# Sums of a routed layer, a layer norm and the preparation of an attention layer made one stage

**Profiler page.** The page is one execution under the profiler, slowest core; times in us unless marked ns, Lnnn a source line. Parts: engine busy times, 40 slices in busy tenths (PEclk is TensorE's granted clock), DMA queues, the critical chain, the costliest instruction groups (busy, mean ns, idle before and its releaser), DMA issues. The chain is left out here.

```text
span 2313.2 us, 39678 instructions
## 1 busy us (share of the span) xinstructions
PE 1937.6 (84%) x12924; PEld 1554.7 (67%) x12925; DVE 1496.9 (65%) x2888; ACT 1179.9 (51%) x2351; POOL 370.1 (16%) x411
## 2 busy tenths in 40 slices
PE   3888888986959849847999699847999996999998
PEld 2445555545945439843489599826988894888887
DVE  7998774336674446664146765468999997455554
ACT  0457884115441128731055577525675554656675
POOL 1000000001300027732012277500000000010010
PEclk9999998997979969978999799967999997999999
DMA  1134556201022126654300555423233221000001
GB/s 55 69 137 189 220 227 237 92 1 42 1 109 99 64 71 188 180 161 164 104 6 19 172 165 171 127 70 114 75 96 110 80 77 28 15 15 15 27 14 45
DMA packets 129402, 222.71 MB, mean 96 GB/s; under 512 B 18717, under 2 KB 93469, under 8 KB 129107
## 3 DMA queue, kind: packets, MB, share of 16 engines
q1 hardware_dynamic: 119111, 192.61, 24.3%
q0 software_dynamic: 10128, 27.93, 4.0%
HBM read 146.26 MB, written 74.24 MB: 95 GB/s over the span
## 5 line engine op out<-in xcount | busy, mean ns | idle before, releaser
L2966 DVE SCALAR_TENSOR_TENSOR att_masked<-dinv_row,att_thr,x_feat 128x512 fp32r<-128x512 f32 x400 | 275.9, 748 | 5.7 <-PE att_ps L3123 1.1
L3123 PE MATMUL att_ps<-att_xl_parts,att_masked 128*128 128x260 f32 x1600 | 237.8, 290 | 18.9 <-DVE att_masked L2966 14.6
L3123 PEld LDWEIGHTS att_ps<-att_xl_parts,att_masked 128*128 128x128 f32 x1600 | 209.3, 190 | 33.7 <-DVE att_masked L2966 20.5
L933 PE MATMUL g_ps<-g_at,g_y 128*128 128x512 f16 x936 | 207.0, 382 | 4.2 <-DVE x_feat L1060 4.2
L2517 DVE TENSOR_TENSOR e_h_low<-a3o_tok,e_h_high 128x512 fp32r<-128x512 f32 (+1 forms) x160 | 113.3, 713 | 146.1 <-ACT e_h_high L2224 146.0
L511 DVE TENSOR_TENSOR hot_key<-o_tok,dinv_row x240 | 202.0, 842 | 0.0
L559 PE MATMUL count_ps<-hot_key,hot_lo 128*128 x960 | 178.6, 311 | 18.5 <-DVE hot_key L511 14.5
L2048 PE MATMUL e_yps<-e_w_high,e_h_high 128*128 128x256 f32 (+1 forms) x640 | 183.9, 287 | 6.4 <-issue 4.0
L2048 PE MATMUL e_yps<-e_w_high,e_h_low 128*128 128x256 f32 (+1 forms) x640 | 182.2, 285 | 0.0
L2048 PE MATMUL e_yps<-e_w_low,e_h_high 128*128 128x256 f32 (+1 forms) x640 | 182.1, 285 | 0.0
L2223 ACT ACTIVATE a3o_tok<-e_hps,e_b 128x512 f32<-128x512 f32 (+1 forms) x160 | 123.1, 769 | 113.6 <-PE e_hps L2024 64.7
(11 more groups left out here) (573 smaller groups left out, 4941.3 us busy)
## 6 DMA issues: line engine op xcount, KB each, us to landing
g_at<-counts_t_high SPq DMA_DIRECT2D x12, 2560.0 KB, 11.8
x_feat<-counts_high SPq DMA_DIRECT2D x40, 640.0 KB, 4.5
e_w_in<-in_L_ffn_W SPq DMA_DIRECT2D x30, 512.0 KB, 3.7
e_w_in<-in_L_ffn_expert_w SPq DMA_DIRECT2D x56, 256.0 KB, 3.9
counts_t_high<-turn_high SPq DMA_DIRECT2D x20, 640.0 KB, 4.6
counts_t_low<-turn_low SPq DMA_DIRECT2D x20, 640.0 KB, 5.7
counts_high<-count_row SPq DMA_DIRECT2D x20, 640.0 KB, 3.0
counts_low<-count_row SPq DMA_DIRECT2D x20, 640.0 KB, 4.1
```

The costliest lines, as they stand in the source:

```text
L933: pe.matmul(ps[:, k, :], y2[:, part, s, k * P:(k + 1) * P], columns(b, s), start=(s == 0 and part == 0), stop=False, skip_group_check=True)
L2966: dve.scalar_tensor_tensor(S[:, n % RING, :], EL[:, it % 2, u - 1, :], thr[:, t, h:h + 1], A[:, t, :], ALU.is_gt, ALU.mult).then_inc(maske ...
L3123: mm = pe.matmul(ps[:, n % 2 * TB + q, 0:PW], side[:, q * P:(q + 1) * P], moving, start=(t == 0), stop=(t == NT - 1))
```

**Starting point.**

| what | value |
|---|---|
| time, median of 3 (lowest to highest) | 2314.85 us (2311.81 to 2316.05) |
| the profiled execution: its own time, its span | 2314.94 us, 2313.2 us |
| busy: TensorE, VectorE, ScalarE, GpSimd | 84%, 65%, 51%, 16% of the span |
| last store of the routed layer waited for; first read of `pair_y` issued | 1497.99 us |
| `bias` of the attention issued; VectorE's first use of it | 1540.63 us; 1544.09 us |
| TensorE idle ahead of the norm's transposes | 39.4 us |
| granted clock of TensorE, 1500 to 1520, 1540 to 1560, 1560 to 1580 us | 0.50, 0.92, 0.59 |
| moved by DMA, 1500 to 1520 us | 246 GB/s |

**Reference program.**

```
...
# routed layer: each row goes through the two experts with the highest logits (8 experts, width 512)
    x = x + _L2_ffn_ref(_layernorm(x)[None], ...)[0]
# attention: 4 heads of 64
    def _L3_gnn_ref(h, W, Wl, Wr, b, edge_index):
        x = h @ W                                   # 256 -> 64
        el, er = x @ Wl.T, x @ Wr.T
        e = exp(leaky_relu(el[src] + er[dst], 0.2))
        w = e / max(segment_sum(e, src), 1e-12)[src]
        heads = [segment_sum(w[:, h] * x[dst], src) for h in range(4)]
        return elu(stack(heads) + b)
    x = x + _L3_gnn_ref(_layernorm(x), ...)
...
```

**Modification.** The routed layer no longer forms its sums; its weights are kept in `late_w`. The norm phase is gone. The attention's first block of instructions loads all pairs of rows into a tile of their own (`att_pairs`, 38 tiles, the last two in `att_acc`) without slots, forms the sums and the statistics in groups of 8, 8 and 4 tiles, and ScalarE, instead of VectorE, scales the rows, into the same tile. TensorE transposes and projects block by block. All `spare_rows` matmuls come behind the last block. The projection matrices are loaded behind the second pair of tiles, and `bias` behind all of them. Each engine's order in the new stage:

```diff
+        with nc.sbuf_tensor("att_pairs", [P, 2 * NT - 2, D], F32) as pairs, nc.Block() as block:
             @block.sync
             def _(sp):
+                for b2 in range(HB):
+                    whole = min(2, N // P - b2 * 2)
+                    for u in range(2):
+                        row = u * NP + b2 * 2 * P
+                        sp.dma_start(pair_rows(u, b2)[:, 0:whole, :],
+                                     m.pair_y[row:row + whole * P, :].rearrange("(t p) d -> p t d", p=P)).then_inc(got[b2], 16)
...
+                    if b2 == 1:
+                        for tile, src, *narrow in mats:
+                            sp.dma_start(tile, src, allow_slow_non_contiguous=bool(narrow)).then_inc(mats_in, 16)
                 sp.dma_start(bias[:, :], b.partition_broadcast(P)).then_inc(w_in, 16)
                 sp.wait_ge(xl_mm, NB)
...
             def _(pe):
...
+                def turn(c):
+                    pe.wait_ge(normed, (c + 1) * TB)
+                    for k in range(DK):
+                        if c:
+                            pe.wait_ge(turned_out, (c - 1) * DK + k + 1)
+                        for q in range(TB):
+                            mm = pe.transpose(ps[:, TURN_BANKS[k], q * P:(q + 1) * P], pairs[:, c * TB + q, k * P:(k + 1) * P],
+                                              m.ident[:, :])
+                        mm.then_inc(turned, 1)
+
+                for c in range(NB):
+                    turn(c)
+                    if c == 0:
+                        pe.wait_ge(mats_in, 48)
                     if c >= 2:
+                        pe.wait_ge(xl_out, c - 1)
+                    pe.wait_ge(turned_out, (c + 1) * DK)
+                    for k in range(DK):
+                        mm = pe.matmul(ps[0:DO, c % 2, :], w_sb[:, k, :], m.xT[:, k, c * BLK:(c + 1) * BLK],
+                                       start=(k == 0), stop=(k == DK - 1))
+                    mm.then_inc(xl_mm, 1)
+                    pe.wait_ge(xl_out, c + 1)
+                    to_tokens(c)
+                    if c:
+                        pe.wait_ge(el_out, c)
+                    pe.matmul(ps[0:H, 3, :], wlr[:, 0, :], xlT[:, c * BLK:(c + 1) * BLK], start=True, stop=True).then_inc(el_mm, 1)
+                pe.wait_ge(picked, 1)
+                for c in range(NB):
+                    mm = spare_rows(c)
+                mm.then_inc(spare_mm, 1)
...
             def _(act):
-                act.activation(pen[:, 0:1], m.ones[:, 0:1], ACT.Exp).then_inc(table_in, 1)
-                for c in range(NB):
+                def rows_out(c):
                     cut = slice(c * BLK, (c + 1) * BLK)
                     act.wait_ge(xl_mm, c + 1)
                     act.activation(xlT[:, cut], ps[0:DO, c % 2, :], ACT.Copy).then_inc(xl_out, 1)
                     act.wait_ge(el_mm, c + 1)
-                    act.activation(el_row[:, cut], ps[0:H, 2 + c % 2, :], ACT.Copy).then_inc(el_out, 1)
+                    act.activation(el_row[:, cut], ps[0:H, 3, :], ACT.Copy).then_inc(el_out, 1)
+
+                act.activation(dummy[:, 0:1], m.ones[:, 0:1], ACT.Sqrt)
+                for c in range(NB):
+                    if c:
+                        rows_out(c - 1)
+                    for g, (lo, hi) in enumerate(GROUPS):
+                        if lo * 2 == c * TB:
+                            act.wait_ge(scored, g + 1)
+                            act.activation(var[:, lo * 2:hi * 2], var[:, lo * 2:hi * 2], ACT.Sqrt).then_inc(stat_root, 1)
+                            act.wait_ge(rooted, g + 1)
+                    for t in range(c * TB, (c + 1) * TB):
+                        act.activation(pairs[:, t, :], m.x[:, t, :], ACT.Identity, bias=off[:, t:t + 1],
+                                       scale=tmp[:, t:t + 1]).then_inc(normed, 1)
+                    for k in range(DK):
+                        act.wait_ge(turned, c * DK + k + 1)
+                        act.activation(m.xT[:, k, c * BLK:(c + 1) * BLK], ps[:, TURN_BANKS[k], :], ACT.Copy).then_inc(turned_out, 1)
+                rows_out(NB - 1)
...
             def _(dve):
...
                 dve.wait_ge(w_in, 16)
                 own.step(dve.tensor_scalar(bias[:, :], bias[:, :], 1.0, None, ALU.subtract))
...
+                def sums(b2):
+                    dve.wait_ge(got[b2], 64 if b2 == HB - 1 else 32)
+                    for u in range(2):
+                        for t in (b2 * 2, b2 * 2 + 1):
+                            R = first if t == NT - 1 else P
+                            own.step(dve.scalar_tensor_tensor(m.x[0:R, t, :], pair_rows(u, b2)[0:R, t % 2, :], m.late_w[0:R, u, t:t + 1],
+                                                              m.x[0:R, t, :], ALU.mult, ALU.add))
+                        dve.wait_ge(own_sem, own.n)
+                    for t in (b2 * 2, b2 * 2 + 1):
+                        own.step(dve.bn_stats(m.tail_st[:, t, :], m.x[:, t, :]))
...
+                for g, (lo, hi) in enumerate(GROUPS):
+                    for b2 in range(lo, hi):
+                        sums(b2)
+                        if g and b2 == lo:
+                            scales(g - 1)
+                            if g == 2:
+                                place(0)
+                                place(1)
+                    spread(g)
+                scales(len(GROUPS) - 1)
+                for c in range(2, NB):
+                    place(c)
```

More of the change, by code:

```diff
@@ L1209, in phase_routed @@
     r.pair_y = nc.dram_tensor(f"{name}_pair_y", (PAIRS + NPT * P, D), F32, kind="Internal").ap()
+    m.pair_y = r.pair_y
     def load_weights(sp, b, i):
@@ L1218, in phase_routed @@
         sb = lambda n, shape, dt=F32: ctx.enter_context(nc.sbuf_tensor(f"{name}_{n}", shape, dt))
-        pair_w = sb("pair_w", [P, 2, NT])
+        pair_w = m.late_w if r.late else sb("pair_w", [P, 2, NT])
         r.get_i, r.put_i = sb("get_i", [P, NPT], I32), sb("put_i", [P, NPT], I32)
@@ L1554, in _ @@
                     sp.wait_ge(y_put[u], 16 * RT * len(range(u, NBK, YB)))
-                for b in range(HB):
+                for b in range(0 if r.late else HB):
                     whole = min(2, N // P - b * 2)
@@ L2711, in tail_root, with phase_attention @@
     act.activation(var, var, ACT.Sqrt).then_inc(root, 1)
-def phase_attention(nc, m, b):
+def phase_attention(nc, m, b, mats):
     H = HEADS
@@ L2733, in phase_attention @@
     weighted, high_done = sem("att_weighted"), sem("att_high")
-    table_in = sem("att_table_in")
+    mats_in, scored, stat_root, rooted, normed, turned, turned_out = (
+        sem(f"att_{n}") for n in ("mats_in", "scored", "stat_root", "rooted", "normed", "turned", "turned_out"))
+    HB = NT // 2
+    got = [sem(f"att_got{i}") for i in range(HB)]
+    GROUPS = ((0, 4), (4, 8), (8, 10))
     late_made, late_high, late_low = sem("att_late_made"), sem("att_late_high"), sem("att_late_low")
@@ L2751, in phase_attention @@
         acc = sb("acc", [P, 2 * TB * (GRP + 1) * PW])
[L2752 to L2756, removed]
+        xe, dummy = sb("xe", [P, NT, H + DA]), sb("dummy", [P, 1])
         neg = m.dinv_row[:, 2 * GRP * BLK:2 * GRP * BLK + TB * GRP * DO].rearrange("p (q h d) -> p q h d", q=TB, h=GRP)
-        rs = sb("rs", [P, 2, TB, GRP])
         ps = ctx.enter_context(nc.psum_tensor("att_ps", [P, 8, BLK], F32))
@@ L2763, in phase_attention @@
         A = m.xT[:, :, :].rearrange("p k n -> p (k n)").bitcast(F16).rearrange("p (t n) -> p t n", t=NT)
+        mean, var, tmp, off = (w_f[:, :, :].rearrange("p t h -> p (t h)")[:, i * NT:(i + 1) * NT] for i in range(4))
         xlT = acc[0:DO, 0:NP]
@@ L2768, in phase_attention, with pair_rows @@
         spare_no = acc[:, 2 * NP:2 * NP + P]
+        TURN_BANKS = (2, 7)
+        last_pair = acc[:, 2 * TB * (GRP + 1) * PW - 2 * D:].rearrange("p (t d) -> p t d", t=2)
+        def pair_rows(u, b2):
+            return last_pair if u and b2 == HB - 1 else pairs[:, u * NT + b2 * 2:u * NT + b2 * 2 + 2, :]
         el = acc[:, 2 * NP + P:2 * NP + P + NT * H].rearrange("p (t h) -> p t h", t=NT)
@@ L2795, in counts @@
                          ).then_inc(a_in[i], 16)
-        with nc.Block() as block:
+        with nc.sbuf_tensor("att_pairs", [P, 2 * NT - 2, D], F32) as pairs, nc.Block() as block:
             @block.sync
             def _(sp):
+                for b2 in range(HB):
[4 more added lines that the diff above has]
+                                     m.pair_y[row:row + whole * P, :].rearrange("(t p) d -> p t d", p=P)).then_inc(got[b2], 16)
+                        if whole < 2:
+                            row += whole * P
+                            sp.dma_start(pair_rows(u, b2)[0:first, whole, :], m.pair_y[row:row + first, :]).then_inc(got[b2], 16)
+                    if b2 == 1:
+                        for tile, src, *narrow in mats:
+                            sp.dma_start(tile, src, allow_slow_non_contiguous=bool(narrow)).then_inc(mats_in, 16)
```

(36 more changed lines are left out.)

**Estimate beforehand.** The path from first pair read to first mask was taken to bound it: late bias, sums near 1517, block 0 at 1532, five 11 us blocks, last rows 1585 against 1565.6, plus 3 us spare rows: +22, 2337 us (2318 to 2349).

**After the run.** The kernel now needs 2.1% more time.

The kernel takes 2361.3 us after the change (median of 4 runs, 2360.3 to 2364.7), against 2313.3 us before (now the median of 4 runs, timed in the same rounds): a ratio of 1.0212, 95% interval 1.0198 to 1.0227, so 2.1% slower, 48 us. The profiled execution took 2361.77 us with a span of 2360.0 us.

What follows compares the result with a forecast made beforehand.

Steps and rivals of the forecast that it cites:

- both named mechanisms: VectorE's first sum waits for the bias load behind all pair loads; each block becomes a serial chain, taken as 11 us.
- Two terms of the sum: First issue of the pair reads at about 1499 us; five blocks of 11 us, from 1532 to near 1587 us.
- the first read at about 1499 us: SyncE's first issue of the pair loads in the new stage: at about 1499 us, against 1497.99 before.
- 11 us a block: Serial chain of ScalarE and TensorE per block: 9.4 us at full clock, about 13 at half, taken as 11.
- the wait for the bias: Bias behind 5.1 MB of pairs in SyncE's queue lands 16 to 20 us after first issue; sums start near 1517.
- the start of block 0 and the end: Five groups of sums and statistics and the factors put block 0 at about 1532; spare-row matmuls at the end add 3 us.
- The case for faster: Bias lands at once, block 0 starts at 1518, 8.5 us a block: about 2311 us; faster given 12%.

**Why the prediction was right in direction and missed in size.**

**What it said.** A load placed behind all others holds VectorE's first sum, the blocks are a serial chain of about 11 us each, and the kernel goes from 2315 to 2337 us, at most 2349 us. It took 2361.3 us. The direction and both named mechanisms were right. Two terms of the sum were too small, the time of the first read by 10.6 us and the five blocks by 12.2 us, which is nearly the whole miss of 24.3 us.

**The main cause.** The change made ScalarE copy out one block's rows before it scales the next, so that scaling, turning, projection and copies of all five blocks stand in one row, with TensorE at half clock nearly throughout: with the scaling and turning moved one block ahead, and nothing else changed, the kernel took 2334.2 us instead of 2361.3 us, which takes back 27.1 of the 48 us. The second cause is the order of the loads: with the small bias load issued first the kernel took 2350.3 us, 11.0 us less, and with both edits 2316.7 us, 44.6 us less. The third is the later first read, told next; it stays in all these kernels.

**Step that failed: the first read at about 1499 us.** The prediction moved it by 1 us from the 1497.99 us of the kernel before, and gave no reason for so little: it put the meeting of the engines behind the routed layer at about that. The first read of the stored rows went out at 1509.58 us, 14.8 us behind VectorE's last routed result instead of 4.65 us. The kernel before had such a meeting as well, but behind the sums, where GpSimd had over 20 us to come to rest unseen. With only a drain of GpSimd put ahead of the first read, and no meeting, the kernel before read 9.0 us later and took 2321.1 us. The hint was in the old trace: 2.4 us passed from GpSimd's last store (1495.58 us) to the first read, with no meeting in between, and the meeting behind the sums, which took 1.3 us, had no indirect stores just ahead of it.

**Term that was mis-sized: 11 us a block.** From the first scaling to the last block's rows 53 us were forecast and 65.2 us measured. The scalings of the blocks start at 1543.60, 1555.60, 1570.01, 1583.83 and 1598.27 us, 13.7 us apart in the mean. The prediction had 9.4 us at full and 13 us at half clock, and took 11, in between. Its own terms do not give these two: 4.05, 1.3, four times 0.55 and 1.6 us add up to 9.15 us before anything overlaps, and with TensorE's part doubled to 14.5 us. And there was little of a middle: the granted clock was 0.53 from 1540 to 1600 us. Only the first block, whose heads' matmuls ran at full clock, was short, at 12.0 us; the next three took 13.8 to 14.4 us. With idle matmuls in the gaps the clock was 0.86, the blocks were 11.2 us apart and the kernel took 2345.8 us, so more work for TensorE raised its clock. The gaps between its matmuls in a block (2.64, 0.78 and 0.68 us) are not the whole reason, though: in the kernel before, TensorE was also granted 0.50 from 1565.60 to 1571.20 us, while it was busy all the time. What lowers the clock there stays open. The four scalings of a block took 2.06 us and not 1.6 us.

The Trainium skill, "TensorE: Matmul & The Clock Gate", section "HAM oscillation — how this bites in real kernels", tells of a kernel whose groups of matmuls are shorter than the waits between them: the clock falls back in each wait, and every group starts at the slow clock. The trace agrees in part. The last two matmuls of the first block's heads took 1.02 us, at full clock, and behind the wait of 2.64 us the next transposes took 1.97 us, where they took 1.09 us at full clock in the kernel that works a block ahead. But here the work of a block is longer than its waits, and it stayed at half clock all the same.

**Right: the wait for the bias.** It was to land 18 us behind the first read, because 5.1 MB lie ahead of it; it was used 19.9 us behind it. The DMA engines were full for nearly all of that time, as this window after the change shows (share of the DMA engines 0.99, 302 GB/s):

```profile
1512.00:1528.00 16.00, 0.00 (x0) 0.00 (x0) 0.82 (x3) 0.00 (x0) 0.00 (x0) 0.50 0.99 302
```

SyncE's issuing alone also took 13.9 us for the 22 loads of pairs and 3 of matrices ahead of the bias (1509.58 to 1523.51 us), but it was done before the data was. From its own issue the bias took 5.95 us until VectorE used it, where it took 3.93 us when issued first. The Trainium skill, "DMA: Bandwidth & Descriptors", section "Queues, rings and completion order", says that each DMA engine takes the descriptors of a ring in order. By that rule the small load had to stand behind the pairs, and the trace agrees: VectorE had it at 1529.46 us, 1.5 us behind the end of that window.

**Right: the start of block 0 and the end.** From the first sum to the first scaling, 15 us were forecast and 14.0 us measured. The spare-row matmuls behind the last block were to cost 3 us, and the last stretch grew by 3.4 us.

**The other side.** The case for faster needed the bias at once, and 8.5 us a block. With both mended, the projections came 6.5 us apart in the mean and the kernel still took 2316.7 us, 0.1 to 0.3% above before: the 15.3 us that the overlap gives back are used up by the first read, 10.6 us later, by a first pair that is waited for 1.5 us longer and by an end that is 4.0 us longer.

**What to carry to other kernels.**

When a phase boundary is moved or two phases are joined, look at what the boundary was hiding, and price it where it will stand: here a meeting of the engines that took 1.3 us behind the sums put the first read off by 9 to 10 us ahead of them, as GpSimd had to come to rest behind its indirect stores. When work is walked by blocks over several engines, let each engine start the next block before it finishes this one; otherwise the pipeline is a row of waits, and TensorE pays a second time by its clock. And when loads go out through one queue, put the ones that are waited for first at its head, small ones above all: here a load of 32 KB behind 5.2 MB kept VectorE waiting for 16.64 us, and issued first 0.69 us.

**What the runs showed of the hardware.**

- GpSimd came to rest about 9 us after SyncE had seen the same indirect stores landed: SyncE's first read stood 4.65 us behind VectorE's last result when it waited for the stores only, and 13.65 us when it also waited for GpSimd's drain.
- TensorE stayed at half clock in a block of which it was busy 70% (9.70 of 13.80 us), with its gaps at 2.64, 0.78 and 0.68 us; in the kernel that works a block ahead it ran at full clock from the second to the fourth projection, with gaps of 0.78 to 1.46 us, and the fifth took 3.67 us again. In the kernel before it was granted 0.50 over 5.60 us in which it was busy throughout.
- Matmuls whose result nobody reads made the kernel 15.5 us faster; the granted clock from 1540 to 1600 us rose from 0.53 to 0.86.
- One SyncE load cost 0.48 us to issue when few stood ahead of it (4 in 1.91 us) and 0.59 us further back (15 in 8.80 us). Over the same time the DMA engines were at a share of 0.99 and moved 302 GB/s.
